# Gated cross-attention block: early copies on ScalarE, half of the W0 split among the first units, W1 loads without a ring

**Profile.** The page is one execution under the profiler, slowest core; times in us unless marked ns, Lnnn a source line. Parts: engine busy times, 40 slices in busy tenths (PEclk is TensorE's granted clock), DMA queues, the critical chain, the costliest instruction groups (busy, mean ns, idle before and its releaser), DMA issues.

```text
span 442.0 us, 7131 instructions
## 1 busy us (share of the span) xinstructions
PE 405.0 (92%) x2284; PEld 291.4 (66%) x2284; DVE 247.1 (56%) x945; ACT 217.2 (49%) x708; POOL 177.0 (40%) x185
## 2 busy tenths in 40 slices
PE   6489888899993989999999999999999999999996
PEld 2356545758572567776758686857677777888884
DVE  5787889756936747566483837484645333222111
ACT  2676867664842515276675625194857311233000
POOL 4667878654742924426081707162430400000000
PEclk9599999999998899999999999999999999999998
DMA  6995234451205011134737021036543000484001
GB/s 197 334 344 211 73 140 173 155 211 52 91 1 176 16 55 54 50 106 145 236 106 229 2 78 32 24 120 198 185 158 128 25 24 24 153 281 163 24 24 47
DMA packets 28212, 53.51 MB, mean 121 GB/s; under 512 B 3088, under 2 KB 13456, under 8 KB 28048
## 3 DMA queue, kind: packets, MB, share of 16 engines
q1 hardware_dynamic: 27456, 52.97, 36.1%
q10 hardware_dynamic: 720, 0.10, 0.1%
HBM read 40.48 MB, written 12.58 MB: 120 GB/s over the span
## 4 chain that ended last, share of the span: by engine, by line
PE 65%; ACT 14%; DVE 9%; POOL 4%; issue 4%; DMA 2%; SPq 0%; DVEq 0%; POOLq 0%
PE bank L841 27%; PE bank L824 22%; ACT probs L410 8%; PE bank L787 7%; PE bank L744 4%; ACT L440 3%; DVE w_split L580 2%; ACT hidden L436 2%; PE bank L762 2%; PE bank L777 2%; DVE w_split L585 1%; PE bank L721 1%; POOL probs L339 1%; DVE probs_t L548 1%; DMA ctx_ring<-in_ctx 1%
## 5 line engine op out<-in xcount | busy, mean ns | idle before, releaser
L841 PE MATMUL bank<-w_split,hidden 128*128 128x512 f32 x512 | 129.8, 405 | 1.6 <-DVE w_split L585 1.6
L841 PEld LDWEIGHTS bank<-w_split,hidden 128*128 128x128 f32 x512 | 94.3, 188 | 31.4 <-issue 11.1
L410 ACT ACTIVATE probs<-probs,minus_max 128x128 f32<-128x128 f32 x224 | 86.5, 388 | 30.1 <-DVE minus_max L531 30.1
L824 PE MATMUL bank<-x_t,w_ring 128*128 128x512 f32 x384 | 93.1, 398 | 3.3 <-ACT hidden L436 3.3
L824 PEld LDWEIGHTS bank<-x_t,w_ring 128*128 128x128 f32 x384 | 71.2, 188 | 24.5 <-issue 5.3
L436 ACT ACTIVATE hidden<-bank,bias 128x512 f16<-128x512 f32 x64 | 43.2, 685 | 66.2 <-PE bank L824 66.2
L339 POOL TENSOR_TENSOR probs<-probs,inv_sum 128x512 f32<-128x512 f32 x56 | 59.7, 1087 | 29.2 <-DVE inv_sum L541 29.0
L600 DVE CAST hidden<-hidden 128x512 fp32r<-128x512 f16 x64 | 31.5, 501 | 71.4 <-ACT hidden L436 71.3
L328 POOL TENSOR_TENSOR qk_cos<-qk_normed,rope_cos 128x640 f32<-128x640 f32 x15 | 23.3, 1554 | 110.5 <-DVE qk_normed L520 110.5
L787 PE MATMUL bank<-w_out,mixed_t 128*128 128x512 f32 x128 | 58.4, 599 | 4.7 <-DVE mixed_t L554 4.5
L531 DVE CUSTOM_DVE_ANT_0 probs<-bank,causal 128x128 f32<-128x128 f32 x224 | 49.3, 286 | 10.4 <-PE bank L762 10.4
(11 more groups left out here) (70 smaller groups left out, 465.5 us busy)
## 6 DMA issues: line engine op xcount, KB each, us to landing
w_ring<-w_split_out SPq DMA_DIRECT2D x48, 512.0 KB, 4.3
w_raw<-in_w_t SPq DMA_DIRECT2D x32, 256.0 KB, 5.2
w_split_out<-w_split SPq DMA_DIRECT2D x16, 512.0 KB, 3.4
x_ring<-in_x SPq DMA_DIRECT2D x16, 256.0 KB, 3.5
out<-x_ring SPq DMA_DIRECT2D x16, 256.0 KB, 2.0
ctx_ring<-in_ctx SPq DMA_DIRECT2D x16, 64.0 KB, 4.1
w_out<-in_w_out_t SPq DMA_DIRECT2D x1, 1024.0 KB, 7.5
norm_w<-in_q_norm_w SPq DMA_DIRECT2D x1, 256.0 KB, 3.9
```

What stands on the lines that cost most here:

```text
L410: nc.scalar.activation(row, row, ACT.Exp, bias=minus_max[:, h:h + 1], scale=-1.0, accum_out=prob_sum[:, h:h + 1]).then_inc(exped, 1)
L824: last = nc.tensor.matmul(ps_ffn[f % 2][:, :], halves[:, cols], x_t[:, k, :], start=(k == 0 and half == 0), stop=(k == KC - 1 and half == 1))
L841: last = nc.tensor.matmul(ps_ffn[t % 2][:, :], hidden[:, f, t * P:(t + 1) * P], w_split[:, f, half * D:(half + 1) * D], start=(f == 0 and ...
```

**Timings so far.**

| what | value |
|---|---|
| time, median of 3 runs | 445.58 us (445.27 to 445.69) |
| profiled execution: time, span | 443.96 us, 442.0 us |
| busy: TensorE, VectorE, ScalarE, GpSimd | 92%, 56%, 49%, 40% |
| first unit of the feed-forward part starts | 85.94 us |
| 60 to 80 us: TensorE, VectorE, ScalarE, GpSimd busy | 18.21, 17.08, 14.54, 15.73 of 20 us |
| 140 to 160 us: TensorE busy, granted clock | 15.23 of 20 us, 0.84 |
| 160 to 200 us: TensorE busy, granted clock | 39.96 of 40 us, 1.00 |

**Reference program.**

```python
q, k = rope(rms_norm(layernorm(x)) * q_norm_w), rope(rms_norm(ctx) * k_norm_w)   # heads of 32
attn = softmax(where(causal, q @ k.T / sqrt(32), -1e30))
x = x + tanh(g_xattn) * ((attn @ ctx) @ w_out.T)
X = layernorm(x).astype(float16)
D = gelu(X.astype(float32) @ W0.T + bias0).astype(float16)
x = x + tanh(g_ffn) * (D.astype(float32) @ W1.T + bias1).astype(float16)
```

**Change tried.** Eight of the 16 W0 chunks are cast and split in the early slots and eight in slot 5, one per unit. In the early slots the fourth bank of transposed probabilities is copied by ScalarE, query copies stand behind all exponentials, the sum of the rotary embedding is done by VectorE, and TensorE does one filler product ahead of each bank (before: one, one, two, two). In slot 4 VectorE scales two of the four groups of probabilities. W1 has a semaphore for each chunk, and its loads no longer wait for earlier splits; its splits stand at other places of the slots. The first rows are awaited before any other large load is issued.

```diff
+SPLIT_EARLY = 8
-W0_CASTS = {-1: range(0, 3), 0: range(3, 8), 1: range(8, 11), 2: range(11, 14), 3: range(14, 16)}
-W0_SUBS = {0: range(0, 5), 1: range(5, 8), 2: range(8, 11), 3: range(11, 14), 4: range(14, 16)}
-W1_SPLITS = {5: range(0, 4), 6: range(4, 12), 7: range(12, 16)}
+W0_CASTS = {-1: range(0, 3), 0: range(3, 5), 1: range(5, 6), 2: range(6, 7), 3: range(7, 8)}
+W0_SUBS = {0: range(0, 5), 1: range(5, 6), 2: range(6, 7), 3: range(7, 8)}
+W1_CASTS = {5: range(0, 4), 6: range(4, 12), 7: range(12, 16)}
+W1_SUBS = {5: range(0, 4), 6: range(4, 8), 7: range(8, 16)}
...
 # SyncE
                 sp.wait_ge(hidden_summed, c + 1)
-                after(sp, w1_split, c - W1_RING + 1)
-                sp.dma_start(w_raw[:, c, D:2 * D], ...).then_inc(w1_landed[c % W1_RING], 16)
+                sp.dma_start(w_raw[:, c, D:2 * D], ...).then_inc(w1_landed[c], 16)
...
-            load_w0(0)
-            load_w0(1)
+            sp.wait_ge(x_landed[0], 32)
             load(1)
...
             for c in range(FC):
+                if SPLIT_EARLY + c < FC:
+                    store_w0(SPLIT_EARLY + c)
                 load_w1(c)
...
 # GpSimd: rope(s)
-                pool.wait_ge(rope_products, 3 * s)
-                nc.gpsimd.tensor_tensor(qk_cos[:, :], qk_cos[:, :], qk_sin[:, :], ALU.add).then_inc(roped, 1)
+                if s > EARLY:
+                    pool.wait_ge(rope_products, 3 * s)
+                    nc.gpsimd.tensor_tensor(qk_cos[:, :], qk_cos[:, :], qk_sin[:, :], ALU.add).then_inc(roped, 1)
...
-                if s < SEQS:
+                if s < SEQS and s != TILES:
                     scale_probs(s, 2)
                     scale_probs(s, 3)
...
 # ScalarE
                 if s:
                     copy_probs(s - 1, 2)
-                exponentials(s, (0, 1, 2))
+                    copy_probs(s - 1, 3)
+                exponentials(s, (0, 1, 2, 3))
                 copy_queries(s + 1)
-                exponentials(s, (3,))
...
                     activate(place + p)
+                    if s == EARLY:
+                        cast_w0(SPLIT_EARLY + p)
...
 # VectorE, early slots
+                subs = W0_SUBS.get(s, ())
                 normalise(s + 1)
-                if s:
-                    copy_probs(s - 1, 3)
                 mask_and_max(s, (0, 1))
                 if s:
                     copy_mixed(s - 1)
                 mask_and_max(s, (2, 3))
+                for f in subs[:len(subs) - 2]:
+                    split_w0(f)
+                add_rope(s + 1)
                 invert(s, 0)
...
                 invert(s, 1)
-                if s:
+                if s == TILES:
+                    scale_probs(s, 2)
+                    scale_probs(s, 3)
+                    normalise_x2(s - 1)
+                elif s:
                     x2_statistics(s - 1)
-                for f in W0_SUBS.get(s, ()):
+                for f in subs[max(0, len(subs) - 2):]:
                     split_w0(f)
...
 # VectorE, slots from EARLY on
+                if s > EARLY + 1:
+                    for c in W1_SUBS.get(s, ())[:4]:
+                        split_w1(c)
...
+                if s > EARLY + 1:
+                    for c in W1_SUBS.get(s, ())[4:]:
+                        split_w1(c)
                 if s == EARLY:
                     widen(place)
+                    split_w0(SPLIT_EARLY)
...
+                for p in range(1, PLACES):
                     widen(place + p)
+                    if s == EARLY:
+                        split_w0(SPLIT_EARLY + p)
...
+                if s <= EARLY + 1:
+                    for c in W1_SUBS.get(s, ()):
                         split_w1(c)
...
 # TensorE, early slots
-                        keep_busy(bank, 1 + g // 2)
-
-                    pe.wait_ge(scaled, GROUPS * s + g + 1)
+                        keep_busy(bank, 1)
+
+                    if s == TILES and g >= 2:
+                        pe.wait_ge(scaled_by_dve, g - 1)
+                    else:
+                        pe.wait_ge(scaled, scaled_before(s) + g + 1)
```

More of the change, by code:

```diff
@@ L41 @@
 W0_RING = 4
-W1_RING = 4
 H16_RING = 3
@@ L79, in x_transposed_before, with scaled_before @@
     return TILES + sum(len(x_transposes(r)) for r in range(s))
+def scaled_before(s):
+    return GROUPS * s - (2 if s > TILES else 0)
 def after(eng, semaphore, value):
@@ L166, in build @@
         w0_landed = [sem(f"w0_landed{r}") for r in range(W0_RING)]
-        w1_landed = [sem(f"w1_landed{r}") for r in range(W1_RING)]
+        w1_landed = [sem(f"w1_landed{c}") for c in range(FC)]
         stored = [sem(f"stored{r}") for r in range(X_RING)]
@@ L192, in build @@
         scaled = sem("scaled")
+        scaled_by_dve = sem("scaled_by_dve")
         probs_transposed = sem("probs_transposed")
@@ L254, in load_w1 @@
                 sp.wait_ge(hidden_summed, c + 1)
-                after(sp, w1_split, c - W1_RING + 1)
-                sp.dma_start(w_raw[:, c, D:2 * D], w1_t[c * P:(c + 1) * P, :])\
-                    .then_inc(w1_landed[c % W1_RING], 16)
+                sp.dma_start(w_raw[:, c, D:2 * D], w1_t[c * P:(c + 1) * P, :]).then_inc(w1_landed[c], 16)
             def store(j):
@@ L264, in _ @@
             sp.dma_start(norm_w[:, 0:D], q_norm_w.partition_broadcast(P)).then_inc(const_landed, 16)
-            load_w0(0)
-            load_w0(1)
+            sp.wait_ge(x_landed[0], 32)
             load(1)
-            for f in range(2, 5):
+            for f in range(0, 3):
                 load_w0(f)
             load(2)
-            for f in range(5, 8):
+            for f in range(3, 5):
                 load_w0(f)
@@ L274, in _ @@
             load(3)
-            for f in range(8, FC):
+            for f in range(5, 8):
                 load_w0(f)
-                if f % 4 == 3:
-                    load(4 + f // 4 - 2)
+            load(4)
             sp.dma_start(bias0[:, :], bias0_in).then_inc(bias_landed, 16)
             sp.dma_start(bias1[:, :], bias1_in.partition_broadcast(P)).then_inc(bias_landed, 16)
-            for f in range(FC):
+            for f in range(8, 12):
+                load_w0(f)
+            load(5)
+            for f in range(5):
                 store_w0(f)
-                if f % 4 == 3:
-                    load(6 + f // 4)
+            for f in range(12, FC):
+                load_w0(f)
+            for f in range(5, SPLIT_EARLY):
+                load(f + 1)
+                store_w0(f)
+            load(9)
             for f in range(W0_RING):
@@ L342, in cast_w1 @@
             def cast_w1(c):
-                pool.wait_ge(w1_landed[c % W1_RING], 16 * (c // W1_RING) + 16)
+                pool.wait_ge(w1_landed[c], 16)
                 nc.gpsimd.tensor_copy(w_split[:, c, 0:D], w_raw[:, c, D:2 * D]).then_inc(w1_hi_done, 1)
@@ L366, in _ @@
             for s in range(SEQS + 1):
-                late_chunks = W1_SPLITS.get(s, ()) if s >= EARLY + 2 else ()
                 if s + 1 < SEQS:
                     rope(s + 1)
-                for c in late_chunks:
-                    cast_w1(c)
+                if s > EARLY + 1:
+                    for c in W1_CASTS.get(s, ()):
+                        cast_w1(c)
                 if s < SEQS:
@@ L376, in _ @@
                     inverse_root(s + 2)
-                if EARLY <= s and s % TILES == 0:
+                if s and s % TILES == 0:
                     x2_inverse_root(s - 1)
-                if s < SEQS:
+                if s < SEQS and s != TILES:
                     scale_probs(s, 2)
                     scale_probs(s, 3)
-                if s and (s < EARLY or s % TILES):
+                if s % TILES:
                     x2_inverse_root(s - 1)
-                if s < EARLY + 2:
-                    for c in W1_SPLITS.get(s, ()):
+                if s <= EARLY + 1:
+                    for c in W1_CASTS.get(s, ()):
                         cast_w1(c)
@@ L466, in _ @@
             copy_probs(EARLY - 1, 2)
+            copy_probs(EARLY - 1, 3)
             copy_x(TILES - 1)
@@ L483, in _ @@
                     activate(place)
+                    cast_w0(SPLIT_EARLY)
                 for p in range(1, PLACES):
                     activate(place + p)
+                    if s == EARLY:
+                        cast_w0(SPLIT_EARLY + p)
                     for j, behind in x_transposes(s):
@@ L538, in invert @@
                 dve.wait_ge(exped, HEADS * s + (half + 1) * HEADS // 2)
-                after(dve, scaled, GROUPS * s)
+                after(dve, scaled, scaled_before(s))
+                if s == EARLY:
+                    dve.wait_ge(scaled_by_dve, 2)
                 nc.vector.reciprocal(inv_sum[:, heads], prob_sum[:, heads]).then_inc(inverted, 1)
@@ L548, in copy_probs, with add_rope, scale_probs @@
                 nc.vector.tensor_copy(probs_t[:, g, :], bank[:, :]).then_inc(probs_copied[g], 1)
+            def add_rope(s):
+                dve.wait_ge(rope_products, 3 * s)
```

(35 more changed lines are left out.)

**Effect.** Run time went down by 2.5%.

| | before | after |
|---|---|---|
| time, median of 4 runs | 445.63 us (445.27 to 446.25) | 433.83 us (433.59 to 434.41) |
| profiled execution: time, span | 443.96 us, 442.0 us | 434.41 us, 432.6 us |
| busy: TensorE, VectorE, ScalarE, GpSimd | 92%, 56%, 49%, 40% | 92%, 57%, 51%, 39% |
| 40 to 80 us: TensorE, VectorE, GpSimd busy | 34.37, 35.35, 31.82 of 40 us | 34.37, 34.15, 25.06 of 40 us |

The ratio is 0.9745, with a 95% interval of 0.9717 to 0.9772: 2.6% faster. Executions of one kernel differ by up to 3 us (on another chip, 13 runs of the kernel before took 443.36 to 446.64 us, at mean granted clocks between 0.971 and 0.984), and the profiled execution of the kernel before was a quick one (443.96 us), so the spans differ by 9.4 us and the medians by 11.8.

What follows compares the result with a forecast made beforehand. VectorE was taken to bound the early slots, with TensorE the next limit, and ring-paced W1 splits to hold up units 8 to 15; 10 + 3 - 1 + 6.5 = 18.5 us gain, hence 427 us, between 417 and 438.

Steps and rivals of the forecast that it cites:

- the second term: Slots of units 8 to 15: without the ring most of TensorE's 7.2 us wait goes, counted as 6.5 us.
- the first: Slots up to the first feed-forward units: 10 us from periods and first slot, plus 3, minus 1 charged.
- the ring alone: Slots of units 8 to 15: ring-paced loads delay VectorE's W1 splits and probability copies; removing the ring gives 6.5 us.
- the sum of the early slots: Five early slots: 2.3 us a slot, 10 us over four periods and the shorter first slot.
- 1.9 us of work off VectorE in each slot: Early slots: copy (0.68) and about two of three splits (2.0) leave VectorE, rotary sum (0.73) joins; 1.9 us net.
- a part of the saved wait for exponentials: Early slots: query copies no longer stand inside the exponentials, which takes part of VectorE's 1.7 us of waiting.
- 2.3 us for every slot: Early slots: gain per slot, with TensorE, busy 18.21 of 20 us with filler, becoming the limit.
- Taking two of three splits from a slot: Early slots: about two of VectorE's three weight splits leave each slot, counted as 2.0 us.
- The last early slot's 3 us: Last early slot: two scalings of 1.157 us leave GpSimd, 3 us more before the first unit.
- The half of W0 moved into slot 5: Units 0 to 7: eight casts and splits return where both engines have room, charged 1 us.
- The start: Start of the kernel: counted as giving nothing either way.
- The danger that was named: Early slots: removed filler lets the granted clock fall, some 2 us longer each, about 448 us; slower overall 0.06.

**Why the direction was right and the sum too large.**

The prediction was 427 us, from a gain of 18.5 us; the kernel took 433.83 us, 11.8 us less than before (9.4 between the two traces). The kernel works in slots, one sequence of attention in each; the first five, slots 0 to 4, hold attention alone, and from slot 5 on feed-forward units stand beside it. The prediction named two stretches: the slots up to slot 5, to which half of the W0 splits move, for which it counted 10 + 3 - 1 = 12 us, and slots 6 and 7, in which W1 is split, for which it counted 6.5. By the traces they gave 2.0 and 7.6. That the time came out only 7 us from the forecast is owed to the second term, which was nearly right, and not to the first, which was six times too large.

**The main cause of the gain is the W1 part.** Before, VectorE had to finish eight W1 splits before it copied the probabilities for the next slot; the splits waited for loads, and the loads, through a ring of four, for earlier splits. TensorE stood 7.2 us behind that. With the ring taken out and four of the eight splits moved behind the copies, and nothing else, the kernel took 436.46 us beside 444.17 (ratio 0.9829), and the wait was 0.8 us. The ring alone gave 440.44 us (0.9925). The mechanism was read rightly. The wait itself shrank by 6.4 us, as counted; the part was worth 7.7, and most of the rest is that TensorE ran slowly behind the wait: from 143 to 148 us the mean granted clock was 0.67, and the products for the scores and values of slot 7 took 3.5 us. With the W1 part alone the clock behind the short wait was 1.00 and they took 2.1. And the prediction spoke of the ring alone, when about half came from the place of the splits.

**The step that failed is the sum of the early slots.** The prediction took 1.9 us of work off VectorE in each slot, added a part of the saved wait for exponentials, said that TensorE "with its filler work, then becomes the limit", and counted 2.3 us for every slot, 10 in all. A mixed copy is VectorE's copy of a sequence's attention output, once per slot. Between these copies the periods were 14.0 us each before, and 11.70, 13.22 and 13.22 after; up to the first feed-forward unit the gain was 4.0 us. So the 2.3 us came once, in the first period, in which TensorE's own order is the whole limit. In the later slots TensorE also waits, in its order, for a row that VectorE normalises for the feed-forward part, and the limit is a loop over both engines: about 6 us of VectorE up to that row, then 7.1 us of TensorE, 2.84 of them filler. This loop is what the prediction left out.

There the 0.8 us gained per slot are about the two filler products that the change drops, 0.43 us each. Three runs show it. With the old filler put back into the changed kernel, the later periods were 14.08 us and the time 439.1 us, ratio 0.9882; the first period kept 1.4 us of its gain. With the filler ahead of the probability banks taken out altogether, the period was 11.69 us and the time 428.43 us, ratio 0.9652. With the filler cut alone in the kernel before, the period stayed at 14.01 us, ratio 1.0008. So in these slots both were needed: the relief of VectorE and GpSimd lets the filler become the limit, and the cut of the filler then decides how much is gained. Which parts of the relief were needed no run separates, save one: the W0 splits were not.

**VectorE's saved work turned into waits.** In the changed kernel VectorE stood 7.0 us between 28 and 84 us in front of its splits, waiting for casts. Taking two of three splits from a slot, counted as 2.0 us, was worth nothing there: with all 16 chunks split early again, the first unit started at 81.61 us instead of 81.91.

**The last early slot's 3 us did not come.** From the fourth mixed copy to the first unit it took 12.68 us before and 12.47 after: GpSimd's two scalings left, but TensorE's part of the same loop took their place.

**The half of W0 moved into slot 5** was charged with 1 us and cost 2.0 by the traces. The prediction looked for room on the engines; the cost came by the transfers. The stores of the late chunks stand ahead of the W1 loads in SyncE's queue, the loads came late, and VectorE held the probability copies of slot 6 for W1 splits, the same pattern as the one removed from slot 7. TensorE stood 2.7 us before the scores of slot 6 instead of 0.8. Behind that wait too the clock was down, to 0.70 from 110 to 113 us. With all of W0 early the wait was 0.8 us again and slot 5 as long as before (26.45 us, against 28.38).

**The start** was counted as nothing, and the first mixed copy came at 31.30 us instead of 31.23. **The danger that was named**, a granted clock that falls in the early slots when filler is dropped, did not appear in the changed kernel: it was 1.00 from 40 to 80 us, and 1.00 too from 40 to 76 us with the filler ahead of the banks gone. The Trainium skill, in "TensorE: Matmul & The Clock Gate", "What's actually happening", gives two states of the clock gate, half and full, set by how busy the engine has been; here it stood at full with TensorE busy 29.18 of 36 us. The danger is not ruled out, though: in the trace of the kernel before with the filler cut alone, the clock was 0.50 from 32 to 34 us and the first period 15.69 us, 1.7 longer than before (the forecast said some 2 us, from no row). That is one execution, and no run shows whether the cut caused it.

**What to carry to other kernels.**

When an engine that sets the period is relieved, follow the chain round one whole period and add up the next loop, filler included, before any gain is counted; equal busy time (34.37 of 40 us on TensorE before and after) does not show which loop binds. Filler that hides in waits today is work on the critical path as soon as the waits go, so it should be cut together with them, with an eye on the granted clock. And look at what stands before a copy that another engine awaits: moving four splits behind it was worth about as much as freeing the loads that they waited for (4.0 and 3.7 us). A long wait of TensorE can cost more than its length: behind the 7.2 us the mean clock was 0.67 over 5 us.

**What the runs showed of the hardware.**

A VectorE instruction on a single column took about five times its shortest time. The timeline of the kernel after (start, length, engine, line, operation):

```profile
59.52 2.04 POOL L354 TENSOR_TENSOR probs_odd<-probs_odd,inv_sum 128x512 f32<-128x512 f32 x2 [2.46 <-DVE inv_sum L562]
...
60.52 1.06 DVE L523 SCALAR_TENSOR_TENSOR k_square<-k_moments 128x1 f32<-128x1 f32 x1
```

It ended at 61.58 us, just as GpSimd's second scaling did (61.56). Over the 16 instructions of this line the median was 1060 ns, against 310 before, and 219 at the least, which puts 0.84 us of waiting into the loop of the early slot shown. The Trainium skill says in "SBUF — State Buffer", "Who interferes with whom", that a VectorE instruction with two inputs in SBUF contends with a GpSimd instruction that reads SBUF, and that the port pair they share is an exclusive lock; the trace agrees (0.22 us of work, 1.06 us in all, ending with GpSimd's). No run took this wait away.
